# Second state space scan: products and factors in another order, and an extra 256-column TensorE product in each step

**Profiler page.** One profiled execution on the slowest core, in us unless ns is written; L12 is line 12 of the kernel. 1 busy time (PEld: TensorE's weight loads), 2 busy tenths in 40 slices (PEclk: granted clock), 3 DMA queues, 4 the chain that ended last, 5 costly groups with the idle time before them and its releaser, 6 DMA issues. The chain is left out here.

```text
span 4516.0 us, 81182 instructions; the slowest of 8 cores (4487.7 to 4516.0 us)
## 1 busy us (share of the span) xinstructions
PE 3506.8 (78%) x29856; PEld 2023.2 (45%) x29856; DVE 2870.5 (64%) x4491; ACT 2236.5 (50%) x4379; POOL 2172.2 (48%) x2081
## 2 busy tenths in 40 slices
PE   5588888685999754993758879788787878796977
PEld 2122233331333223661437657466575756354555
DVE  5999993447888566445647567374766665466643
ACT  3555654135666412662127556465565656321655
POOL 0499980003777111760428557284655655034633
PEclk8688999796555776996879989899898989875887
DMA  1000000000000000003213323132232322100000
GB/s 43 0 1 1 1 1 24 10 2 2 0 0 0 5 0 21 1 1 103 66 66 115 105 72 110 67 105 91 82 107 79 104 68 87 39 1 26 1 21 4
DMA packets 87931, 184.04 MB, mean 41 GB/s; under 512 B 17623, under 2 KB 34207, under 8 KB 84594
## 3 DMA queue, kind: packets, MB, share of 16 engines
q1 hardware_dynamic: 86578, 175.70, 12.2%
q0 software_dynamic: 960, 3.15, 0.2%
HBM read 128.47 MB, written 50.33 MB: 40 GB/s over the span
## 5 line engine op out<-in xcount | busy, mean ns | idle before, releaser
L471 PE MATMUL L_attn_Y<-L_attn_hC,ident 128*128 128x512 f32 x768 | 559.1, 837 | 32.9 <-POOL L_attn_hC L562 29.3
L3091 POOL TENSOR_TENSOR L_ffn_l_t<-L_ffn_l_t 128x512 f32<-128x512 f32 x288 | 369.5, 1283 | 353.9 <-DVE L_ffn_l_t L3147 353.7
L495 ACT ACTIVATE L_attn_dA<-L_attn_dt,L_attn_A 128x512 f32<-128x512 f32 x384 | 265.5, 692 | 237.0 <-DVE L_attn_h L644 233.5
L3145 DVE TENSOR_TENSOR L_ffn_l_t<-L_ffn_l_A,w_L_ffn_tabs 128x512 f32<-128x512 f32 x288 | 195.9, 680 | 216.8 <-ACT L_ffn_l_sq L3000 215.3
L555 POOL TENSOR_TENSOR L_attn_dBx<-L_attn_dtx,L_attn_BS 128x512 f32<-128x512 f32 x256 | 320.1, 1277 | 5.6 <-ACT L_attn_BS L500 5.5
L3103 POOL TENSOR_TENSOR L_ffn_l_t<-L_ffn_l_t,L_ffn_l_rn 128x512 f32<-128x512 f32 x288 | 304.1, 1057 | 21.4
L2880 PE MATMUL L_ffn_l_A<-L_ffn_w_high,L_ffn_h_high 128*128 128x512 f32 x412 | 211.8, 514 | 97.7 <-DVE L_ffn_h_low L3187 71.6
L471 PEld LDWEIGHTS L_attn_Y<-L_attn_hC,ident 128*128 128x128 f32 x768 | 154.0, 240 | 244.6 <-issue 164.9
L644 DVE TENSOR_TENSOR_SCAN L_attn_h<-L_attn_dA,L_attn_h,L_attn_dBx 128x512 f32<-128x512 f32 x192 | 240.5, 1276 | 26.7 <-issue 21.9
L644 DVE TENSOR_TENSOR_SCAN L_attn_h<-L_attn_dA,L_attn_dBx 128x512 f32<-128x512 f32 x192 | 230.6, 1217 | 32.7 <-issue 21.4
L2912 PE MATMUL L_ffn_l_T<-ident,L_ffn_l_t 128*128 128x128 f32 x1152 | 196.3, 296 | 50.5 <-POOL L_ffn_l_t L3103 44.4
(11 more groups left out here) (448 smaller groups left out, 9309.1 us busy)
## 6 DMA issues: line engine op xcount, KB each, us to landing
L_ffn_l_vs<-L_ffn_vd SPq DMA_DIRECT2D x552, 128.0 KB
L_ffn_vd<-L_ffn_l_vn SPq DMA_DIRECT2D x75, 512.0 KB, 3.2
w_L_ffn_wqkv<-in_L_ffn_wqkv SPq DMA_DIRECT2D x6, 1536.0 KB, 8.1
w_L_ffn_tabs<-in_L_ffn_tabs SPq DMA_DIRECT2D x6, 1408.0 KB, 5.8
w_L_ffn_wo<-in_L_ffn_wo SPq DMA_DIRECT2D x6, 512.0 KB, 6.8
w_L_ffn_w<-in_L_ffn_w SPq DMA_DIRECT2D x8, 384.0 KB, 3.1
x<-in_xT SPq DMA_DIRECT2D x1, 2048.0 KB, 9.5
L_attn_x<-x SPq DMA_DIRECT2D x1, 2048.0 KB
```

Of the source, the lines that this page charges most:

```text
L471: nc.tensor.matmul(Y[o][:, half(s)], chip.ident[:, :], hC[:, k % HC, :], start=state(s) == 0, stop=state(s) == NS - 1).then_inc(Y_ps, 1)
L495: nc.scalar.activation(dA[k % DA][:, :], dt[:, o, span(s)], ACT.Exp, scale=A[:, o, state(s):state(s) + 1]).then_inc(dA_in, 1)
L3091: nc.gpsimd.tensor_tensor(here, here, t2[:, g % 2, :, :, :], ALU.add).then_inc(sum_in, 1)
L3145: nc.vector.tensor_tensor(t1[:, g % TRING, :, :, :], x, table(0), ALU.mult).then_inc(t1_in, 1)
```

**Old kernel.**

- median of 3 runs: 4511.96 us (4507.6 to 4516.88)
- the profiled execution: 4517.81 us, span 4516.0 us
- spans of the 8 cores: 4487.7 to 4516.0 us
- mean granted clock of the 8 cores: 0.816 to 0.820
- busy over the span: PE, DVE, ACT, POOL: 78%, 64%, 50%, 48%
- decay L495, second scan, one instruction: 692 ns
- linear part L510, quotient L512: 708 ns, 762 ns
- factor L568, product L574 (GpSimd): 1289 ns, 1272 ns
- scan L644, first and second half: 1221 ns, 1281 ns
- uB L658, weighing L653 (VectorE): 679 ns, 681 ns

**Reference program.**

```python
dt = jax.nn.softplus(dt_unproj @ W_dt.T + b_dt)
u = jax.nn.silu(conv(x @ W_x.T))
A = -jnp.exp(A_log)
A_tilde = jnp.exp(dt[..., None] * A)
B_tilde = jnp.where(jnp.abs(A) < 1e-08, dt[..., None], (A_tilde - 1.0) / (A + 1e-10))
def step(h, ins):
    A_t, B_t, Bp_t, Cp_t, u_t = ins
    h = A_t * h + B_t * Bp_t[:, None, :] * u_t[:, :, None]
    y_t = jnp.einsum('bn,bdn->bd', Cp_t, h)
    return (h, y_t)
```

**Patch.** All of it acts in the scan stage of the second scan alone. ScalarE makes the linear part of a step ahead of its decay, and no longer between decay and quotient. GpSimd makes the product of step s + 1 ahead of the factor of step s + 2, and no longer behind it. TensorE runs one more product in each of 126 steps, ahead of the spreading of B: the identity times 256 columns of `chip.x`, in float32, into the left half of the same bank of Bb, which the spreading of B then overwrites whole. Its result is read by nobody.

```diff
--- before.py
+++ after.py
@@ -471,11 +471,17 @@
                         nc.tensor.matmul(Y[o][:, half(s)], chip.ident[:, :], hC[:, k % HC, :],
                                          start=state(s) == 0, stop=state(s) == NS - 1).then_inc(Y_ps, 1)
 
+                    def keep_array_busy(bank):
+                        nc.tensor.matmul(bank, chip.ident[:, :], chip.x[:, 0:CH // 2], start=True, stop=True)
+
                     pe.wait_ge(pick_in, 1)
                     spread_B(0)
                     spread_B(1)
                     for s in range(STEPS + 1):
                         if s + 2 < STEPS:
+                            if not from_conv:
+                                need(pe, B_used, s + 2 - NB + 1)
+                                keep_array_busy(Bb[(s + 2) % NB][:, 0:CH // 2])
                             spread_B(s + 2)
                         if s < STEPS:
                             spread_C(s)
@@ -504,10 +510,13 @@
                         need(act, hC_p, kept_C[s] - 1)
                         nc.scalar.activation(CS[:, kept_C[s] % 2, :], Cb[:, :], ACT.Copy).then_inc(CS_in, 1)
 
-                    def quotient(s):
+                    def linear_part(s):
                         n = state(s)
                         need(act, Bt_in, s - 1)
                         nc.scalar.activation(flat_dt[:, s % 2, :], dt[:, 0, span(s)], ACT.Copy, scale=flat[:, n:n + 1]).then_inc(flat_in, 1)
+
+                    def quotient(s):
+                        n = state(s)
                         act.wait_ge(dA_in, s + 1)
                         nc.scalar.activation(quo[:, s % 2, :], dA[s % DA][:, :], ACT.Identity,
                                              scale=invk[:, n:n + 1], bias=ninvk[:, n:n + 1]).then_inc(quo_in, 1)
@@ -522,6 +531,7 @@
                         keep_B(1)
                     else:
                         for s in range(2):
+                            linear_part(s)
                             decay(s, 0)
                             quotient(s)
                     for s in range(STEPS):
@@ -534,6 +544,7 @@
                                 if o == 0 and s + 2 < STEPS:
                                     keep_B(s + 2)
                         elif s + 2 < STEPS:
+                            linear_part(s + 2)
                             decay(s + 2, 0)
                             quotient(s + 2)
                         if s % PER == PER - 1 - SPLIT_AHEAD and s // PER + 1 < BATCH:
@@ -595,10 +606,10 @@
                                 i = r // 4 - 1
                                 scaled_input(b + 1, i // HALVES, i % HALVES)
                         else:
+                            if s + 1 < STEPS:
+                                product(s + 1)
                             if s + 2 < STEPS:
                                 factor(s + 2)
-                            if s + 1 < STEPS:
-                                product(s + 1)
 
                 @block.vector
                 def _(dve):
```

**Effect.** Run time went down by 1.0%.

The changed kernel takes 0.9898 of the time of before, 95% interval 0.9866 to 0.993: 4462.99 us in the profiled execution, span 4461.2 us, against 4517.81 and 4516.0 us before. In some executions, of every kernel, the cores of one die or of both show a lower granted clock and take longer; ratios, scan lengths and single times here are of the others. All of the difference lies in the second scan.

What follows compares the result with a forecast made beforehand. TensorE at clock 0.50 was taken to bound the second scan; 128 steps falling from 3.15 to 2.75 us gain 51 us, and 4512 - 51 gives 4461 us, range 4440 to 4515.

Steps and rivals of the forecast that it cites:

- TensorE bounds the stage, so the orders alone are worth almost nothing.: Second scan: TensorE busy 50.00 of 50 us at clock 0.50, 3.15 us a step; the two new orders alone gain almost nothing.
- The extra product costs about 1.0 us a step at the lower level, 4.15 us in all.: Second scan at clock 0.50: half of Y's columns add about 1.0 us to the 3.15 us step, making 4.15.
- It lifts the clock, for nine tenths of the time.: Second scan: the extra product brings TensorE's clock up nine tenths of the time; staying at 0.50 would give about 4638 us.
- At full clock TensorE needs 2.1 us a step, and others bound it at 2.65.: Second scan at full clock: TensorE about 2.1 us a step; VectorE and GpSimd work 2.54 us, with small waits 2.65.
- Mean step 2.75 us, gain 51 us.: Second scan: 2.65 and 4.15 us steps average 2.75 against 3.15; over 128 steps the gain is 51 us.

**Why the prediction was right.**

The forecast was 4461 us from 4512, a gain of 1.1%; measured were 0.9898 of before, and 4462.99 us in the profiled execution. **The main cause: at the lower of its two clock levels TensorE was the bound of the second scan, 3.15 us a step with 50.00 of 50 us busy. The extra product, worthless in itself, brings the clock to the upper level for most of the stage, and the new order of GpSimd's operations lets the other engines follow; the stage falls from 400.7 to 343.7 us.** With the extra product alone the clock rose but the stage took 393 to 396 us. With the two orders alone it took 400.5 us and the kernel 1.0018 of before (0.9981 to 1.0055). With the product and GpSimd's order it took 344 us, with the product and ScalarE's order 361 to 363 us.

Point by point:

- *TensorE bounds the stage, so the orders alone are worth almost nothing.* Right: 400.5 us against 400.7.
- *The extra product costs about 1.0 us a step at the lower level, 4.15 us in all.* A little too high: from one spreading of B over the partitions to the next it took 4.01 us, so it cost 0.86.
- *It lifts the clock, for nine tenths of the time.* Right in kind, argued from the first scan, where steps that add into Y twice brought the clock back to 1.00 within about 5 us. The mean granted clock in the stage was 0.91 to 0.95; since full and half are the two levels, the share at full is twice that less one, 0.82 to 0.90. That the clock would rise at all was taken from where the step lies between the two scans and not worked out, and a smaller product would not have done: with 128 extra columns in place of 256 the clock rose late and fell again, differently on each core, and the stage took 367 to 410 us. And the product is needed for holding the level too: run in the first 8 of each 32 steps only, it left the clock to fall 6 to 14 us after its last one, and the stage took 377 to 382 us. Which property of the product counts, its columns, its rows, its type or its place in the step, no run here separates.
- *At full clock TensorE needs 2.1 us a step, and others bound it at 2.65.* Right: 2.15 and 2.63 to 2.64 us. GpSimd bounds it, 47.48 of 50 us busy.
- *Mean step 2.75 us, gain 51 us.* The mean was 343.7 / 127 = 2.71, and the profiled spans differ by 54.8 us. With what was measured put in (0.87 of the time at full, 2.63 and 4.01 us) the sum gives 2.75 again; why the stage is 0.04 us a step shorter than that is open.

One step was missing, and that the number came out all the same is owed to the change and not to the forecast. The 2.65 us were taken from the busy times of VectorE and GpSimd, as if any order could reach them. The old one can not: GpSimd made the factor of step s + 2 before the product of step s + 1, so that product waited for a quotient, a decay and the scan of step s - 1. Decay, linear part, quotient, factor, product and scan then made a loop of 6.04 us over two steps, 3.02 us each, hidden before by TensorE's 3.15. The order of ScalarE takes the linear part out of it (5.54 us, 2.77 a step); that of GpSimd lets its product follow the factor of the same step, so that the same loop spans three steps and no longer binds. With that in place ScalarE's order added nothing: 344 us with or without it. The forecast called the orders almost worthless alone and never said that the gain hung on them: all but 7 us of the stage's 57 came only with an order changed, and all of it only with GpSimd's.

On the clock the Trainium skill, page "TensorE: Matmul & The Clock Gate", section "What's actually happening", says that the throttled level is the default and that activity releases it. The runs agree on both halves: the clock went from 0.50 to 1.00 with the extra product and was back at 0.50 some 6 to 14 us after it was left out. Its table has the full clock follow on sustained work. There the trace of the kernel before differs: TensorE's records fill 50.00 of 50 us and the clock is 0.50 to the end of the stage, and the measurement decides.

**What to carry to other kernels.**

Where TensorE is full at a granted clock of 0.50, look at its clock before its work: a product of 256 columns more in each step, with one engine's order mended, made this stage 14% shorter (343.7 us in place of 400.7). Before counting on a higher clock, follow one loop from a buffer's release back to itself through all engines and divide by the steps it spans, since the next bound may lie in the order of another engine's list and not in its busy time. Then test the parts one by one: here the extra product and GpSimd's order gave all of the gain, and ScalarE's order, which gives two thirds of it in place of GpSimd's (361 to 363 us), gave nothing on top.

**What was not expected of the hardware.**

A GpSimd operation of 1.27 us takes 2.33 us beside a VectorE operation that reads both operands from SBUF. The changed kernel has it once in each of the first three sequences, when VectorE makes the low part of the next sequence's B and C (L639, the split):

```profile
1247.41 1.22 DVE L639 TENSOR_TENSOR L_attn_parts<-L_attn_dbl,L_attn_parts 32x1024 fp32r<-32x1024 f32 x1
1247.43 2.33 POOL L579 TENSOR_TENSOR L_attn_Bt<-L_attn_flat_dt,L_attn_quo 128x512 f32<-128x512 f32 x1
...
1251.12 0.49 PE L451 MATMUL L_attn_Cb<-L_attn_parts,L_attn_pick 64*128 64x512 f32 x1 [1.27 <-DVE L_attn_hC L664]
```

```profile
1250.00:1255.00 5.00, 3.88 (x8) 1.93 (x9) 4.63 (x6) 3.95 (x6) 4.87 (x4) 0.77 0.00 0
1255.00:1260.00 5.00, 5.00 (x8) 2.01 (x7) 4.39 (x7) 4.16 (x6) 4.73 (x5) 0.50 0.00 0
```

Since GpSimd sets the pace there, the delay runs on to TensorE, which sits idle 1.27 us, and the clock falls right behind: 0.77 in the window from 1250 to 1255 us and 0.50 in the next two of 5 us. Two of the three such places end so on this core; at the third the factor takes 2.33 us as well and the clock stays at 1.00. Over all eight cores 13 of the 24 such places end so. The clock falls as often (14 of 24) where VectorE finishes the output of one of these sequences. There a GpSimd operation beside VectorE's multiplication of two SBUF operands takes 2.08 to 2.26 us, and TensorE waits up to 1.90 us on this core. Steps at 0.50 with the extra product cost 4 us each, and the falls are part of what keeps the clock from 1.00. The Trainium skill, page "GPSIMD Engine Reference", section "Specifications", lists contention with VectorE instructions that have two SBUF inputs. The trace agrees: VectorE's uB, hC and scan, which read one operand from PSUM, leave GpSimd's operations at 1.26 to 1.29 us. That these delays cause the falls of the clock is read from the order of events, with 11 of the 24 splits against it, and was not tested by moving the split.
